# Transformer block on one Trainium2 core: the order in which attention takes its 32 units

### What does this kernel compute?

```python
qkv = x @ w_qkv                                   # x: [1, 4096, 256]
q, k, v = (to_heads(t) for t in split(qkv, 3))    # each [1, 16, 4096, 16]
scores = einsum('bhqd,bhkd->bhqk', q, k) / sqrt(16.)
scores = where(causal, scores, lowest)
attn = softmax(scores, axis=-1)
o = einsum('bhqk,bhkd->bhqd', attn, v)
```

### Which lines change?

The list of units is written as blocks upward, with the four groups of a block next to each other, for blocks 0 and 1 as well. Before, the units of blocks 0 and 1 were interleaved. From block 2 on the order is the same, and the places 0 to 7 hold the same eight units.

```diff
-UNIT_ORDER = [(0, 0), (0, 1), (1, 0), (0, 2), (1, 1), (0, 3), (1, 2), (1, 3)]
-UNIT_ORDER += [(q, g) for q in range(2, CHUNKS) for g in range(GROUPS)]
+UNIT_ORDER = [(q, g) for q in range(CHUNKS) for g in range(GROUPS)]
 UNITS = len(UNIT_ORDER)
```

### What does the profiler show before the change?

How to read it: one execution, slowest core, us unless ns; L and a number is a source line. 1 busy time by engine, 2 the same in 40 slices (tenths; PEclk the granted TensorE clock), 3 DMA queues, 4 the chain that set the end, 5 groups by cost and what they waited for, 6 DMA issues and landing times. The chain is left out here.

```text
span 2617.0 us, 51101 instructions
## 1 busy us (share of the span) xinstructions
PE 2180.6 (83%) x19150; PEld 985.8 (38%) x19151; DVE 1874.0 (72%) x2497; ACT 1471.2 (56%) x2047; POOL 649.3 (25%) x750
## 2 busy tenths in 40 slices
PE   3888736899999999999999999999795399999930
PEld 2444422222222222222222222222352299999930
DVE  7777525688989889998999999998452344444456
ACT  1344313567677777777777877778453133333335
POOL 3000023215544352222220000000134133333313
PEclk9898876889899999999999999999786599999965
DMA  2112245133522322411130000010233711111152
GB/s 85 36 62 81 81 97 88 37 93 120 138 79 103 80 95 73 93 61 60 48 77 29 28 16 28 28 38 12 89 101 108 275 48 48 49 48 48 42 193 83
DMA packets 104061, 196.10 MB, mean 75 GB/s; under 512 B 11840, under 2 KB 71744, under 8 KB 101696
## 3 DMA queue, kind: packets, MB, share of 16 engines
q1 hardware_dynamic: 79408, 99.70, 14.0%
q0 software_dynamic: 24464, 93.78, 10.3%
HBM read 91.71 MB, written 101.61 MB: 74 GB/s over the span
## 5 line engine op out<-in xcount | busy, mean ns | idle before, releaser
L952 ACT ACTIVATE a_P<-a_R 128x1024 f32<-128x1024 f32 (+3 forms) x1152 | 1091.3, 954 | 437.0 <-PE a_R L1153 410.9
L1011 DVE TENSOR_REDUCE a_mx<-a_R 128x2 f32<-128x1024 f32 (+1 forms) x1024 | 1187.8, 1204 | 160.5 <-PE a_R L1169 81.4
L1198 PE MATMUL a_O<-a_P,a_V 128*17 128x256 f32 (+4 forms) x8960 | 704.2, 387 | 33.1 <-ACT a_P L952 20.0
L1169 PE MATMUL a_R<-a_K,a_Q 48*128 48x512 f16 (+3 forms) x2304 | 438.3, 377 | 98.1 <-DMA a_V<-v_d 30.6
L1153 PE MATMUL a_R<-a_Q,a_K 49*128 49x512 f16 (+3 forms) x2304 | 440.0, 379 | 18.4 <-DVE a_mx L1011 16.0
L875 POOL TENSOR_SCALAR_AFFINE_SELECT a_P<-a_P 128x256 f32<-128x256 f32 x256 | 104.5, 408 | 1066.0 <-ACT a_P L952 1066.0
L1153 PEld LDWEIGHTS a_R<-a_Q,a_K 49*128 49x128 f16 x2304 | 111.4, 93 | 496.1 <-issue 254.2
L1600 ACT ACTIVATE e_g<-e_H,k_tri 128x256 f32<-128x256 f32 x312 | 130.9, 471 | 264.6 <-PE e_H L1652 264.6
L1198 PEld LDWEIGHTS a_O<-a_P,a_V 128*17 128x17 f32 x8960 | 152.5, 96 | 301.5 <-issue 225.4
L1169 PEld LDWEIGHTS a_R<-a_K,a_Q 48*128 48x128 f16 x2304 | 112.1, 94 | 291.1 <-ACT a_P L952 160.7
L1652 PE MATMUL e_H<-e_xT,W 128*128 128x256 f16 x1872 | 212.5, 274 | 5.1 <-DVE e_xT L1609 5.1
(11 more groups left out here) (256 smaller groups left out, 1690.8 us busy)
## 6 DMA issues: line engine op xcount, KB each, us to landing
places_d<-k_h POOLq DMA_DIRECT2D x45, 780.0 KB, 7.0
k_h<-in_w POOLq DMA_DIRECT2D x16, 1024.0 KB, 6.1
wt_d<-a_parts POOLq DMA_DIRECT2D x16, 1024.0 KB, 4.7
W<-wt_d SPq DMA_DIRECT2D x16, 1024.0 KB, 19.2
e_x<-places_d SPq DMA_DIRECT2D x39, 260.0 KB, 2.7
qk_d<-f_parts SPq DMA_DIRECT2D x8, 1024.0 KB, 5.4
a_Q<-qk_d SPq DMA_DIRECT2D x48, 128.0 KB, 5.2
a_K<-qk_d SPq DMA_DIRECT2D x48, 128.0 KB, 9.7
```

The costliest lines, as they stand in the source:

```text
L952: act.activation(Pt[:, n % P_SLOTS, :, c0:], R[:, 2 * slot:2 * slot + 2, c0:], ACT.Exp, scale=HD ** -0.5 / (QK_SCALE * QK_SCALE)).then_inc ...
L1011: dve.tensor_reduce(row.rearrange("p (b a t) -> p b a t", b=2, a=2)[:, :, pr, t], R[:, 2 * slot:2 * slot + 2, 0:width], AX.X, ALU.max).the ...
L1169: mm = pe.matmul(R[:, 2 * slot + b, at:at + width], queries(q)[rows, pair, t * P:(t + 1) * P], Kt[rows, pair, kk * CHUNK:kk * CHUNK + widt ...
L1198: mm = pe.matmul(O[h * VW:h * VW + HD + 1, cols], V[:, kk * TPC + j, g * GROUP + h, :], Pt[:, (2 * step + h // 2) % P_SLOTS, h % 2, cols], ...
```

### How fast was the old version?

| | |
|---|---|
| time, median of three runs | 2624.5 us (2619.6 to 2624.81) |
| profiled execution: its time / its span | 2618.78 us / 2617.0 us |
| granted TensorE clock, mean of the span | 0.906 |
| TensorE busy | 2180.6 us (83%) |
| VectorE busy | 1874.0 us (72%) |
| ScalarE busy | 1471.2 us (56%) |
| GpSimd busy | 649.3 us (25%) |
| first scores of attention's second pass | at 419.7 us |
| first scores of unit (2, 0) | at 567.9 us |

### Did it help?

New time over old: 0.9977, so close to no change.

The changed kernel takes 2614.95 us (median of 8 runs, 2611.96 to 2617.17) where the kernel before takes 2620.58 us (8 runs, 2615.72 to 2624.81): a ratio of 0.9977, with a 95% interval of 0.9966 to 0.9987, or about 6 us less.

A forecast was written before the change was run, and what follows sets the result against it. The first eight units follow one another without slack, TensorE idle for 19.5 of 148.2 us; places 0 to 5 falling from 101.2 to 92.4 us gain about 9 us on the path, giving 2615.5 us, range 2609 to 2624.

The forecast's parts named there:

- The pairing: First eight units: engines' work unchanged, only what runs side by side changes; gain about 9 us, all of it TensorE idle.
- short units of 10.5 and 9.5 us: Places 1 and 2: 14.3 us of TensorE less about 4.7 for eight tiles, with little idle.
- The first six units: Places 0 to 5: 101.2 us before; afterwards some 12, 10.5, 9.5, 17, 21.7 and 21.7, together 92.4 us.
- "TensorE never waiting" for the shift: Successor's transpose, copy and DMA fitted into 4.8 us without TensorE waiting; about 6 us of work follow in a short unit.
- this way to lose: Block-0 units: shift trip plus 1.3 us of output issuing exposed three times loses 18 us, giving 2633 us; slower 0.09.

### Why was the prediction right in sign and time, and where two of its terms were off?

**The cause.** A unit is one block of 512 queries for four of the heads, and while it runs, the next units' maximum tiles are worked off beside it. The new order is faster because it puts side by side loads that fit: two block-1 units, with 14 us of exponentials each on ScalarE, now run beside 14 maximum tiles on VectorE instead of 6, and two block-0 units, with 6 us each on ScalarE, beside 6 tiles instead of 14. With the outputs' DMAs put behind the shift rows in both orders, the first eight units took 147.7 us in the old order and 135.2 in the new: 12.5 us, of which 9.4 are idle time of TensorE (20.6 to 11.2 us). TensorE's waits for VectorE fell from 10.4 to 5.2 us and those for ScalarE and GpSimd from 8.0 to 4.5. An order that leaves one block-1 unit with 6 tiles, where the old has two, had 15.3 us of idle time and a median of 2614.7 us, between 2620.84 in the old order and 2605.3 in the new. As the change stands, most of the gain is given back by a new wait, and 4.0 us were left in the traces (148.2 to 144.2); by the times it is about 6 (2620.58 to 2614.95 us, ratio 0.9977, 0.9966 to 0.9987).

**The pairing, right.** The prediction said that the engines' work is unchanged and that idle time of TensorE would shrink by about 9 us, with short units of 10.5 and 9.5 us. With the outputs late in both orders it shrank by 9.4. The first six units went from 101.3 to 89.6 us, where 101.2 and 92.4 were forecast; the last two gave 0.8 us more. The two short units took 8.97 and 8.54 us, at full clock, and account for 2.5 of the 2.8 us. Their estimate was 14.3 us of TensorE, read at a clock of 0.90, less 4.7 for eight tiles, a figure for which no row was given: 9.6 us of busy time, where 8.4 and 7.1 were measured at 1.00.

**"TensorE never waiting" for the shift: the step that failed.** The prediction held that the way of a unit's negated maxima (transpose, copy, DMA into the query tile; the row that arrives is the shift) takes at most 4.8 us and that a short unit has 6 us of work to cover it. The 6 us were right: transpose at 431.25, last work at 437.26 us. The way took 9.1 us. The 4.8 us came from a place where the previous unit's output had been sent 8 us earlier; in a short unit the four DMAs of the output leave directly ahead of the shift row. The row's consumer then starts 5.8 us after the end of its issue, where in the old order it could start after at most 3.0, and the issue begins 1.3 us later. That made waits of 3.1 and 2.4 us, 3.1 and 3.1 in a second trace. With the shift rows sent first they were gone and the kernel took 2605.3 us (ratio 0.9932, 0.9913 to 0.995) where the changed kernel took 2614.68 on the same chip (0.9973, 0.996 to 0.9986). In one execution each, with only the first output moved only the first wait went (2.7 us were left at the second place), and with only the second moved only the second (3.1 us were left at the first). So in the change as it stands idle time shrank by 3.0 us (19.5 to 16.5) and not by 9.

The prediction had named this way to lose, with the output's issue in it, and priced it at 18 us for three full exposures. It came true twice and in part. The third place, the start of (0,1), has no output ahead of it and no wait; the start of (1,0) follows a unit with 14 tiles, long enough.

**What else the waits cost.** Moving the outputs gave 9.0 us in the stretch: 5.3 of idle time, which is the two waits, and 3.7 of busy time of TensorE for the same work. In (0,2) the work took TensorE 9.60, 9.23 and 9.57 us in the three traces with 3.1 us of idle ahead of it (clocks of 0.72, 0.77 and 0.67), and 7.12 and 8.50 us in the two without (1.00 and 0.86). But the lower clock came without a wait too, only later: in the trace with 7.12 us it began at 451.3 us, in the next unit, and lasted for 23.6 us, so that unit took TensorE 1.0 us more than in the changed kernel. Another 2.7 us are in (1,1), 22.04 against 19.32 us of busy time; in the second trace of the changed kernel, which has both waits, this unit took 19.42. So a single trace can't say what the waits cost by the clock. The runs say a little more: the granted clock of the whole span was 0.911 in the mean of six runs with the outputs late and 0.907 in ten of the changed kernel, and the medians differ by 9.4 us, more than the 5.5 to 6.2 us of the waits. That the waits bring the lower clock is not shown.

**The sum.** In the traces: 12.5 us from the pairing less 9.0 for the waits and what went with them, plus 0.5 between the two traces of the old order, which is the 4.0 measured. The forecast was 9 us less; the pairing gave more, a wait that had been put at nothing took most of it back, and about 6 us were left. That the forecast time, 2615.5 us, lies so near the measured 2614.95 is luck: it was reckoned from 2624.5 us, the median of three runs of the kernel before, and the median of eight is 2620.58. The same 9 us taken from that would have given 2611.6.

### What carries over to other kernels?

When units are reordered, balance each unit against the work that is woven into it, not the totals: the same engine work took 12.5 us less. Then follow every small transfer that gates a unit through its queue, and read its latency from a place with the same DMAs ahead of it; the 4.8 us read where nothing was directly ahead became 9.1 us here. Issue the transfer that someone waits for ahead of the one that nobody does.

### What did the runs show of the hardware?

A shift row of two DMAs of 2 KB, issued directly behind four DMAs of 34 KB each, let its consumer start 5.8 us after its own issue had ended, in all six cases seen (5.81 to 5.86 us, in four traces); with nothing directly ahead it was at most 3.0 us. DMAs directly behind did not hold it like that: in this case of at most 3.0 us, six loads of 128 KB each were issued right behind the shift row. The Trainium skill, in "DMA: Bandwidth & Descriptors", section "Queues, rings and completion order", says that the descriptors of one queue row are consumed in ring order on each DMA engine and that the semaphore's increment lands only after every earlier write of that engine. The runs agree in direction: the small transfer's signal came later behind larger writes to memory, by at least 2.8 us beyond their issuing. They do not tell waiting in the ring from waiting for the earlier writes.

The granted clock of TensorE moved between its two levels (0.50 and 1.00) inside this stretch in every trace, at other places each time. The spells at the lower level lasted from about 2 us to over 20: 23.6 us at 0.50 in the new order with the outputs late, 26.6 us at 0.50 in the order between the two, where TensorE was busy for 22.4 and 25.7 us of them. A matmul group with V of 512 columns took 1.05 us or 1.9 us for the same work. In a stretch of 148 us this moves single units by 1 to 2.7 us, as much as the effects under study, so units are compared here only with the clock beside them.
